# Four graph attention layers on eight cores: the adjacency queue is released by the first half of x instead of by the weights

**Profile.** How to read it: one execution, slowest core, us unless ns; L and a number is a source line. 1 busy time by engine, 2 the same in 40 slices (tenths; PEclk the granted TensorE clock), 3 DMA queues, 4 the chain that set the end, 5 groups by cost and what they waited for, 6 DMA issues and landing times.

```text
span 511.8 us, 7831 instructions; the slowest of 8 cores (503.1 to 511.8 us)
## 1 busy us (share of the span) xinstructions
PE 445.8 (87%) x3078; PEld 300.3 (59%) x3078; DVE 392.4 (77%) x713; ACT 259.9 (51%) x402; POOL 60.1 (12%) x57
## 2 busy tenths in 40 slices
PE   1389579479999899999999999999999968963996
PEld 1389577134555465455555455655556668863996
DVE  3287861997879649977788899868989862978794
ACT  1367011983895454684855775595594003261200
POOL 2000450030002000000000020000000320345220
PEclk9879969969999979999999999999999998897799
DMA  3950000200220220210211220221111100000011
GB/s 78 267 181 1 1 0 1 85 2 0 83 82 6 78 83 1 79 73 18 83 41 45 82 80 6 82 84 33 51 43 43 41 2 1 0 3 0 1 42 42
DMA packets 12165, 24.64 MB, mean 48 GB/s; under 512 B 2256, under 2 KB 6864, under 8 KB 12128
## 3 DMA queue, kind: packets, MB, share of 16 engines
q1 hardware_dynamic: 11440, 23.73, 14.3%
q10 hardware_dynamic: 688, 0.40, 0.4%
HBM read 22.95 MB, written 1.18 MB: 47 GB/s over the span
## 4 chain that ended last, share of the span: by engine, by line
PE 72%; issue 10%; DVE 5%; POOL 4%; ACT 4%; DMA 4%; ACTq 0%; SPq 0%; DVEq 0%; POOLq 0%
PE ps L1204 42%; PE ps L1221 9%; PE ps L1322 6%; PE ps L1306 5%; DMA x_all<-x_in 3%; PE ps L1280 3%; POOL rstd L376 2%; DVE h L522 2%; PE ps L1145 2%; PE ps L1163 1%; ACT mask_off L1083 1%; PE ps L1185 1%; ACT sign L1033 1%; DMA a_cols<-a_in 1%; PE ps L1271 1%
## 5 line engine op out<-in xcount | busy, mean ns | idle before, releaser
L1204 PE MATMUL ps<-tiles,v 128*128 128x512 f32 x512 | 230.9, 602 | 3.4 <-ACT v L1021 3.4
L583 DVE SCALAR_TENSOR_TENSOR tiles<-r_row,batch_cols,mask_gt 128x1024 f32<-128x1024 f32 x128 | 164.4, 1306 | 44.2 <-PE ps L1204 42.2
L1204 PEld LDWEIGHTS ps<-tiles,v 128*128 128x128 f32 x512 | 95.3, 192 | 108.8 <-issue 101.9
L1033 ACT ACTIVATE sign<-r_row,batch_cols 128x1024 bf16<-128x1024 f32 x128 | 136.0, 1137 | 0.0
L1221 PE MATMUL ps<-v,tiles 128*128 128x129 f32 x768 | 100.1, 293 | 8.3 <-issue 5.5
L1221 PEld LDWEIGHTS ps<-v,tiles 128*128 128x128 f32 x768 | 97.5, 209 | 11.2 <-issue 7.9
L1041 ACT ACTIVATE z<-ps 128x1024 f32<-128x1024 f32 x15 | 15.4, 1024 | 81.1 <-issue 68.7
L1306 PEld LDWEIGHTS ps<-weight_part,sign 128*128 128x128 bf16 x1024 | 30.6, 96 | 23.0 <-issue 14.2
L376 POOL TENSOR_TENSOR rstd<-var_eps,minus_half 128x8 f32<-128x8 f32 x8 | 19.0, 2380 | 201.2 <-DVE var_eps L508 201.2
L583 DVE SCALAR_TENSOR_TENSOR tiles<-r_row,q,mask_gt 128x1024 f32<-128x1024 f32 x32 | 41.9, 1335 | 1.0 <-ACT r_row L937 0.9
L1021 ACT ACTIVATE v<-h,batch_cols 128x128 f32<-128x128 f32 x128 | 39.0, 391 | 0.0
(11 more groups left out here) (126 smaller groups left out, 306.1 us busy)
## 6 DMA issues: line engine op xcount, KB each, us to landing
scale_row<-scales_d SPq DMA_DIRECT2D x16, 512.0 KB, 3.9
r_row<-row_exps_d SPq DMA_DIRECT2D x15, 512.0 KB, 4.8
tiles<-adj_t_in SPq DMA_DIRECT2D x8, 512.0 KB, 11.4
x_all<-x_in SPq DMA_DIRECT2D x2, 512.0 KB, 7.9
scales_d<-scale_t SPq DMA_DIRECT2D x64, 1.0 KB
out<-x_all SPq DMA_DIRECT2D x4, 256.0 KB, 2.7
off<-w_out_in SPq DMA_DIRECT2D x1, 512.0 KB, 12.8
w_heads<-w_in_in SPq DMA_DIRECT2D x1, 512.0 KB, 10.6
```

The source lines that it names most:

```text
L583: nc.vector.scalar_tensor_tensor(tiles[:, k, :], r_row[:, m % ROWS, :], q_j, mask[:, k, :], ALU.max, ALU.mult).then_inc(tile_ready, 1)
L1033: nc.scalar.activation(sign[:, k, :], r_row[:, m % ROWS, :], ACT.Sign, bias=batch_cols[:, b, MINUS_Q, k, hd:hd + 1]).then_inc(sign_ready, 1)
L1204: last = nc.tensor.matmul(acc_t(m, half), v[:, m % 2, k, 0:D], tiles[:, k, half * HALF:(half + 1) * HALF], start=(k == 0), stop=(k == T - 1))
```

**Old kernel.**

- time, median of 3 runs: 512.21 us (510.54 to 514.05)
- the profiled execution: 513.57 us, span 511.8 us, slowest of 8 cores (503.1 to 511.8 us)
- PE (matmul) busy: 445.8 us, 87%
- DVE busy: 392.4 us, 77%
- ACT busy: 259.9 us, 51%
- POOL busy: 60.1 us, 12%
- chain that ended last: PE 72%, issue 10%, DVE 5%, POOL 4%, ACT 4%, DMA 4%

**Computes.**

```python
# x (16, 1024, 128), adj (1024, 1024)
def masked_layer(h, adj, W, a):                     # layers 0, 2 (then elu), 3
    Wh = h @ W
    s_src, s_dst = Wh @ a[:128], Wh @ a[128:]
    e = leaky_relu(s_src[:, :, None] + s_dst[:, None, :], 0.2)
    return softmax(where(adj > 0, e, NEG_BIG)) @ Wh

def head_layer(h, adj, W, a, avg_w, avg_b):         # layer 1, 8 heads
    hW = einsum('bnd,hde->hbne', h, W)
    e = softmax(leaky_relu(s1[..., :, None] + s2[..., None, :], 0.2))
    att = where(adj > 0, e, -9e15)
    return einsum('hbnd,h->bnd', sigmoid(att @ hW), avg_w[0]) + avg_b[0]

for layer in (L0, L1, L2, L3):
    h = maximum(layernorm(x), 0.0)
    x = x + layer(h, adj, ...)
```

**Modification.** The wait of SyncE's queue for the three weight transfers is taken out. It still waits for the first half of x, at the same point as ScalarE's queue, so the first adjacency tile, the second half of x and the other seven tiles are issued while the weights of the masked layers are under way.

```diff
@@ -311,7 +311,6 @@
             sp.dma_start(x[:, 0], x_h[0].rearrange("(t p) d -> p t d", p=P)).then_inc(x_in[0], 16)
 
             sp.wait_ge(x_in[0], 16)
-            sp.wait_ge(w_loaded, 48)
             for jt in range(T):
                 sp.dma_start(adj_rows[:, jt, :], adj_t_h[jt * P:(jt + 1) * P, :]).then_inc(adj_in[jt], 16)
                 if jt == 0:
```

**Forecast.** The first 45 us were taken as bound by a chain of transfers, not PE. With the weights as the new limit, the maximum would start at 21.9 against 24.2, a gain of 2.3 us: 509.9 us, range 507.2 to 513.0.

**Outcome.** The edit cost 1.2% of the run time.

With the wait for the weights taken out the kernel took 518.70 us (median of 4 runs, 517.03 to 518.90) against 512.50 us (4 runs, 510.54 to 514.05) before on the same chip. The ratio is 1.0116, with an interval of 1.0075 to 1.0157: slower by 1.2%, where 509.9 us had been forecast. The profiled execution took 518.62 us, its slowest core 516.8 us.

The account below looks back on a forecast made before the run.

Parts of the forecast that it names:

- the second half of x would be issued 4.84 us earlier: Queue releases at the start: removing the wait from 6.06 to 10.90 lets the second half of x go 4.84 us earlier.
- the column maximum of map 0, DVE's first step on the values, would from then on hang on the weights: Start of the maximum on DVE: 21.9 by way of the weights, 21.2 by the second half of x; the later sets it.
- the weights would finish 3.8 us later, at 14.7: Weight queue beside the large queue: 43 packets each wait 89 ns in turn, so the weights finish 3.8 us later, at 14.7.
- a shift at the maximum would reach the end: After the column maximum: row, first tiles and products follow in program order, so a shift there should reach the end.
- From landed weights to copied values 7.2 us: From weights landed to values copied by ACT: 7.2 us as before, giving 21.9 for the maximum.
- The way to slower: Weights queue behind the burst, 12.8 us from issue, landing at 19.8; maximum 2.8 us later, 515.0 us; slower by over 1% 0.05.
- TensorE's clock: Whole kernel: a shift of the clock could swamp the gain; no size or chance of its own given.

**Why the prediction was wrong.**

The prediction put the time at 509.9 us, a gain, with a range of 507.2 to 513.0. It was 518.7 us against 512.5.

The main cause of the loss is that the last of the three weight transfers landed 11.2 us later: on the slowest core a_cols, 11 KB, landed at 22.1 us instead of 10.9, because it was issued just behind the release of 4 MB of adjacency and 0.5 MB of x and had to share the DMA engines with them. TensorE's first matmul needs it, and everything behind is in program order. With all three weight transfers issued ahead of the burst, and the burst released just as early, the kernel took 510.1 us against 511.3 before on that chip; with a_cols alone taken out of the way 514.2; with a_cols put first, so that a 192 KB transfer was last, 519.9 us and a landing 18.6 us after issue. With only the second half of x released early, and the adjacency held back until the weights were there, it took 510.8 us.

Point by point:

- That the second half of x would be issued 4.84 us earlier: right in kind, it was issued at 6.22 instead of 11.38. Right too that the column maximum of map 0, DVE's first step on the values, would from then on hang on the weights and not on it.
- That the weights would finish 3.8 us later, at 14.7: this is the step that failed. It let the two queues take turns row by row, so that each of the 43 weight rows of an engine waited for one average row (89 ns) of the other queue. The delay was 11.2 us on the slowest core, three times as much, and 18.5 - 10.3 = 8.2 us in the mean of the cores. What the estimate left out is that a transfer has landed only when its last row has, while it priced the average one. Half of the rows of a_cols ended 14.1 - 8.9 = 5.2 us later than before on the slowest cores (4.5 us in the mean of all), not far from 3.8, but the last one 21.7 - 10.4 = 11.3 us later. A transfer ends with one small record for each of the 16 DMA engines; of the 48 records of the three transfers the last came at 21.7 us and the one before it at 19.1, so that for the last 2.6 us TensorE waited for one engine of 16. Why that engine was so late stays open. The place in the queue decided too: 11 KB landed 15.4 us after issue in the last place and 4.8 us in the first. Moreover the average of 89 ns stands for rows that are far apart: a row of the adjacency, 4 KB, took about 0.2 us, and a row of x, 512 B, about 0.03 us. Beside the second half of x alone the last weights landed at 12.3 us, a delay of 1.4 us.
- The Trainium skill, "DMA: Bandwidth & Descriptors", section "Queues, rings and completion order", says that a DMA engine goes round its queues by packets of typically 9 to 17 descriptors, and not one descriptor at a time. The trace does not decide it: half of the rows of a_cols came 5.2 us later, not far from the 3.8 us of single rows in turn, and the last row 11.3 us later; how many rows a turn held no run here shows.
- That a shift at the maximum would reach the end: right in the main. The maximum started 29.90 - 24.22 = 5.68 us later on the slowest cores and the time rose by 6.2 us; in the mean of the cores 4.9 us at the maximum made 4.4 us of span.
- From landed weights to copied values 7.2 us were taken from before: the kernel after has 29.27 - 22.13 = 7.1 us. This term held; put on the measured landing, the sum would have given a loss of 29.3 - 24.2 = 5.1 us.
- The way to slower was named, the weights queueing behind the burst, with 12.8 us from issue and 515.0 us in all. It was the true course, and even its price was too low: 15.4 us. Its 515.0 us were left outside the range, which ended at 513.0, and slower by over 1%, as it came, had a chance of 5%, though the row that gave the 12.8 us, a 512 KB transfer in the same burst, was the nearest thing in the trace to a transfer that meets the adjacency. The 3.8 us rested on no row of two queues side by side.
- TensorE's clock is no cause of the loss. Its mean granted clock on the slowest core was 0.942 before and 0.943 after. Both kernels had one stretch at the lower level (0.50, 1.2 GHz) around the first products of map 0's tiles with its values, from 23 to 32 us before and from 35 to 41 after, behind a time in which TensorE had mostly stood idle; and the 5.68 us were already lost at the maximum, at 29.90, where the record of the kernel after still had 1.00.

**What to carry to other kernels.**

A small transfer that the first matmul needs has to be down, or at least out of the queue, before a burst of large ones is released; a second queue gives it no right of way, as both share the DMA engines. A wait that looks like lost time can be what keeps them apart: to get the time back, move the small transfers ahead, and only then drop the wait. When the landing of a transfer beside a burst has to be estimated, take the landing of another transfer in such a burst, not bytes or rows divided by a rate, and look at every core. Where several transfers count on one semaphore, a landing read from its steps is certain for the last of them only. When the start of a queue is rearranged, look where ScalarE's table load ends up.

**What the hardware showed that was not expected.**

A transfer's delay in a crowd depends more on its place in the queue than on its size. On the slowest core of each kernel, in the order of issue, the three transfers needed 6.8, 11.9 and 15.4 us with sizes of 192, 192 and 11 KB (the second by its last row), and 4.8, 9.3 and 18.6 us with 11, 192 and 192 KB. The cores are also far apart: the same a_cols landed 8.5 us after issue on core 0 and 15.4 us on core 6 of one execution, where it had been 2.6 to 4.2 us on all cores before.

TensorE can be slow under a full granted clock. Here are the first 16 products with w_wide of map 0, in the timeline of the kernel with all weights ahead, of the kernel before, and of the kernel before on core 0 (start us, us, engine, line, operation):

```profile
15.76 3.81 PE L1162 MATMUL ps<-w_wide,h_t 128*128 128x130 f32 x16 [1.25 <-ACT h_t L899]
```

```profile
14.21 2.66 PE L1163 MATMUL ps<-w_wide,h_t 128*128 128x130 f32 x16
```

```profile
14.11 3.80 PE L1163 MATMUL ps<-w_wide,h_t 128*128 128x130 f32 x16
```

In all three stretches the granted clock of the records is 1.00, and yet the products took 3.81, 2.66 and 3.80 us; 16 products of the same shape took 1.95 us later on in the kernel before, at 33.60. Idle time just ahead of them does not tell the slow from the fast: the first had two idle times, 3.36 and 1.25 us, but the third had no more of a gap than the second. Over the cores they took 2.63 to 3.80 us in the kernel before, 3.36 in the mean, and 3.39 to 3.81 with all weights ahead, 3.66 in the mean. So 1.15 us of what the early weights had gained went there on the slowest cores, and 0.3 us in the mean; the cause behind it was not tested.
